# Expert layers: the first matrix as three matmuls on high and low parts

## The diff under test

The weights W1 get a high part W1h, written by a ScalarE copy into the type fp32r, and a low part W1l = W1 - W1h, which GpSimd writes over W1. The transposed rows get the same two parts, the high one by ScalarE, the low one by VectorE. The first matrix of a tile becomes high x high + high x low + low x high, three fp32r matmuls that add up in one PSUM bank. The ScalarE copies and the GpSimd subtracts run at the start of each expert part.

```diff
--- before.py
+++ after.py
@@ -1038,7 +1038,9 @@
 
     def head(sb, ps, sem):
         W2 = sb("w_out_T", [P, E, FC, D])
-        s_w2 = sem("w_out")
+        W1h = sb("w_in_T_hi", [D, E, NW, FF], F32R)
+        W1l = W1.bitcast(F32R)
+        s_w2, s_wh, s_wl, s_xh = (sem(n) for n in ("w_out", "weights_hi", "weights_lo", "rows_T_hi"))
         pr = sb("probs", [P, NT, E])
         gt = sb("greater", [P, NT, E, E])
         eq = sb("equal", [P, NT, E, E])
@@ -1072,7 +1074,7 @@
         ej_f = sb("expert_of_tile_f", [1, NS_T])
         ej = sb("expert_of_tile", [1, NS_T], I32)
         Xg = sb("rows_gathered", [P, NGB, D])
-        XT = sb("rows_T", [D, 2, P])
+        XTh, XTl = (sb(f"rows_T{n}", [D, 2, P], F32R) for n in ("_hi", "_lo"))
         Hd = sb("hidden", [P, 2, FF])
         Rl = sb("relu", [P, 2, FF]) if gated else None
         HT = sb("hidden_T", [P, 2, FC, P])
@@ -1150,6 +1152,9 @@
             pool.tensor_copy(lane[:], lane_i[:])
             pool.tensor_copy(part_f[:], part_i[:]).then_inc(s_const, 1)
             clear(pool, old)
+            for e in range(E):
+                pool.wait_ge(s_wh, e + 1)
+                pool.tensor_tensor(W1l[:, e], W1[:, e], W1h[:, e].bitcast(F32), ALU.subtract).then_inc(s_wl, 1)
 
             def gather(j):
                 wait(pool, s_xp, j - NGB + 1)
@@ -1202,9 +1207,10 @@
                 pe.wait_ge(s_xt, j + 1)
                 wait(pe, s_act, j - 1)
                 for n in range(NW):
-                    last = pe.matmul(Hb[n][j % 2][:], XT[:, j % 2, :],
-                                     W1[:, bass.ds(expert[j], 1), n, :].rearrange("p e f -> p (e f)"), start=True,
-                                     stop=True)
+                    for i, (x, wx) in enumerate(((XTh, W1h), (XTh, W1l), (XTl, W1h))):
+                        last = pe.matmul(Hb[n][j % 2][:], x[:, j % 2, :],
+                                         wx[:, bass.ds(expert[j], 1), n, :].rearrange("p e f -> p (e f)"),
+                                         start=(i == 0), stop=(i == 2))
                 last.then_inc(s_h, 1)
 
             def hidden_T(j):
@@ -1225,7 +1231,7 @@
 
             rows_T(0)
             rows_T(1)
-            pe.wait_ge(s_w, 16 * E)
+            pe.wait_ge(s_wl, E)
             pe.wait_ge(s_w2, 16 * E)
             pe.wait_ge(s_ej, 2)
             hidden(0)
@@ -1240,13 +1246,22 @@
                     output(j - 1)
 
         def scalar(act):
+            act.wait_ge(s_w, 16 * E)
+
+            def weights_hi(e):
+                act.activation(W1h[:, e], W1[:, e], ACT.Copy).then_inc(s_wh, 1)
+
+            for e in range(2):
+                weights_hi(e)
             act.wait_ge(s_dve, 2)
             act.activation(pr[:], pr[:], ACT.Exp).then_inc(s_exp, 1)
+            for e in range(2, E):
+                weights_hi(e)
 
             def rows_T(j):
                 act.wait_ge(s_xp, j + 1)
                 wait(act, s_h, j - 1)
-                act.activation(XT[:, j % 2, :], Xb[:], ACT.Copy).then_inc(s_xt, 1)
+                act.activation(XTh[:, j % 2, :], Xb[:], ACT.Copy).then_inc(s_xh, 1)
 
             def hidden(j):
                 act.wait_ge(s_h, j + 1)
@@ -1353,6 +1368,10 @@
                 wait(dve, s_tp, j - 1)
                 dve.tensor_tensor(Hd[:, j % 2, :], Hb[1][j % 2][:], Rl[:, j % 2, :], ALU.mult).then_inc(s_act, 1)
 
+            def rows_T_lo(j):
+                dve.wait_ge(s_xh, j + 1)
+                dve.tensor_tensor(XTl[:, j % 2, :], Xb[:], XTh[:, j % 2, :].bitcast(F32), ALU.subtract).then_inc(s_xt, 1)
+
             def hidden_T(j):
                 dve.wait_ge(s_tp, j + 1)
                 wait(dve, s_yp, j - 1)
@@ -1364,9 +1383,13 @@
                     dve.wait_ge(s_sc[j % NYB], scattered(j - NYB))
                 dve.tensor_copy(Yr[:, j % NYB, :], Yb[:]).then_inc(s_yr, 1)
 
+            rows_T_lo(0)
+            rows_T_lo(1)
             if gated:
                 gate(0)
             for j in range(NS_T + 1):
+                if j + 2 < NS_T:
+                    rows_T_lo(j + 2)
                 if gated and j + 1 < NS_T:
                     gate(j + 1)
                 if j < NS_T:
```

## The computation

```python
# layer 0, on layer-normed rows; topk_vals are softmax probabilities, K = 2 of 8 experts
for eid in range(8):
    w = sum(where(idx == eid, vals, 0), axis=-1)
    h = gelu(x_flat @ w1[eid].T)          # 128 -> 512
    out = out + w[:, None] * (h @ w2[eid].T)   # 512 -> 128

# layer 1: gated, weights of the two choices rescaled to sum 1
g = einsum('td,efd->etf', xt, Wg)         # 128 -> 512
u = einsum('td,efd->etf', xt, Wu)         # 128 -> 512
h = relu(g) * u
out = einsum('te,etd->td', combine, einsum('etf,edf->etd', h, Wd))
```

## Baseline

| what | value |
| --- | --- |
| time, median of 3 runs | 1710.11 us (1704.49 to 1711.82) |
| the profiled execution's own time | 1703.17 us, span 1701.4 us |
| mean granted TensorE clock | 0.889 of full speed |
| busy share of the span: TensorE / VectorE / ScalarE / GpSimd | 79% / 68% / 49% / 50% |
| loop of layer 0, stretch 400 to 515 us: busy TensorE / GpSimd | 101.96 / 71.43 us of 115 us, clock 0.96 |
| loop of layer 1, stretch 1545 to 1677 us: busy TensorE / GpSimd | 127.14 / 72.17 us of 132 us, clock 0.98 |
| a GpSimd f32 subtract-like operation of 128 x 1024 (line 1748, state-space stage) | 2365 ns mean |

### Profiler output for the unedited kernel

One profiled execution on the slowest core, in us unless ns is written; L12 is line 12 of the kernel. 1 busy time (PEld: TensorE's weight loads), 2 busy tenths in 40 slices (PEclk: granted clock), 3 DMA queues, 4 the chain that ended last, 5 costly groups with the idle time before them and its releaser, 6 DMA issues. The chain is left out here.

```text
span 1701.4 us, 28320 instructions
## 1 busy us (share of the span) xinstructions
PE 1338.8 (79%) x8134; PEld 1035.4 (61%) x8134; DVE 1149.0 (68%) x2491; ACT 842.1 (49%) x1961; POOL 852.8 (50%) x983
## 2 busy tenths in 40 slices
PE   5999999556882799999999999545787774526994
PEld 4888888454661699999999998311232222224663
DVE  5777774654336576676767766679999986974444
ACT  4777775522321466666666766474554541311221
POOL 4555553323664566665656665413667662033552
PEclk9999999767996799999999999866999996557997
DMA  3222221420112100000000000100000002020113
GB/s 84 64 68 63 64 67 33 105 75 25 45 40 77 35 22 19 19 21 17 21 17 17 21 18 1 33 0 1 0 1 0 0 0 99 1 75 22 37 39 89
DMA packets 91971, 61.07 MB, mean 36 GB/s; under 512 B 13554, under 2 KB 86135, under 8 KB 91888
## 3 DMA queue, kind: packets, MB, share of 16 engines
q1 hardware_dynamic: 86320, 50.60, 10.8%
q0 software_dynamic: 4992, 9.32, 2.1%
q10 hardware_dynamic: 576, 0.13, 0.0%
HBM read 43.19 MB, written 17.73 MB: 36 GB/s over the span
## 5 line engine op out<-in xcount | busy, mean ns | idle before, releaser
L633 POOL TENSOR_TENSOR x_probs<-x_probs,x_recip_den 128x578 f32<-128x578 f32 (+1 forms) x192 | 213.6, 1112 | 227.7 <-DVE x_recip_den L541 227.7
L1748 POOL TENSOR_TENSOR ss_states_c<-ss_states,ss_c_rows 128x1024 f32<-128x1024 f32 x64 | 151.3, 2365 | 94.6 <-DVE ss_states L1716 86.3
L1666 PE MATMUL ss_y_ps<-ss_states_c,all_ident 128*128 128x512 f32 x256 | 135.1, 653 | 45.6 <-POOL ss_states_c L1748 36.6
L310 PE MATMUL x_probs_T_ps<-all_ident,x_probs 128*96 128x128 f32 (+2 forms) x1152 | 158.9, 274 | 10.8 <-DVE x_probs_T_lo L560 4.2
L560 DVE TENSOR_TENSOR x_probs_T_lo<-x_probs_T_ps,x_probs_T_hi 97x768 fp32r<-97x768 f32 x128 | 122.4, 956 | 48.7 <-ACT x_probs_T_hi L424 46.1
L424 ACT ACTIVATE x_probs_T_hi<-x_probs_T_ps 97x768 fp32r<-97x768 f32 x128 | 103.8, 811 | 101.7 <-PE x_probs_T_ps L310 101.7
L310 PEld LDWEIGHTS x_probs_T_ps<-all_ident,x_probs 128*96 128x96 f32 (+2 forms) x1152 | 133.9, 136 | 26.0 <-issue 11.8
L1716 DVE TENSOR_TENSOR_SCAN ss_states<-ss_decay,ss_drive 128x1024 f32<-128x1024 f32 x64 | 146.0, 2282 | 0.0
L415 ACT ACTIVATE x_probs<-x_scores,x_neg_max 128x289 f32<-128x289 f32 x256 | 125.6, 499 | 4.5 <-DVE x_neg_max L534 3.2
L323 PE MATMUL x_values_ps<-x_probs_T_hi,x_ctx_rows_hi 96*128 96x256 f32 (+1 forms) x384 | 119.1, 310 | 1.2 <-DVE x_probs_T_lo L560 0.8
L275 PE MATMUL x_keys_T_ps<-all_QT,all_M 128*128 (+1 forms) x768 | 108.8, 287 | 13.0 <-PEq L735 6.6
(11 more groups left out here) (433 smaller groups left out, 3590.2 us busy)
## 6 DMA issues: line engine op xcount, KB each, us to landing
x_ctx_rows<-in_ctx SPq DMA_DIRECT2D x64, 96.0 KB
kv_a<-x_normed_rows SPq DMA_DIRECT2D x64, 96.0 KB
x_ctx_rows<-kv_a SPq DMA_DIRECT2D x64, 96.0 KB
moe1w_w_in_T<-in_moe_w_in_T SPq DMA_DIRECT2D x8, 512.0 KB, 6.9
x_ctx_rows<-in_ctx SPq DMA_DIRECT2D x64, 32.5 KB
kv_b<-x_normed_rows SPq DMA_DIRECT2D x64, 32.5 KB
x_ctx_rows<-kv_b SPq DMA_DIRECT2D x64, 32.5 KB
moe0w_w_in_T<-in_moe_w_in_T SPq DMA_DIRECT2D x8, 256.0 KB, 4.4
```

The lines of the kernel that those rows point to most:

```text
L310: last = pe.transpose(Tp[0:rows[c], o // 512, o % 512:o % 512 + P], Pr[:, par(j), r, cols[c]:cols[c] + rows[c]], w["ident"][:])
L633: pool.tensor_tensor(Pr[:, par(j)], Pr[:, par(j)], RD[:, par(j), :].rearrange("p (r o) -> p r o", o=1).to_broadcast([P, 2, KEYS]), ALU.mul ...
L1666: last = pe.matmul(Yp[:, h, :], w["ident"][:], HC[:, i % 2, h, :], start=(n == 0), stop=(n == NS - 1))
L1748: pool.tensor_tensor(HC[:, i % 2], H[:, i % 2], both(cs[:, i % 2, :]), ALU.mult).then_inc(s_hc, 1)
```

## On the chip

The kernel now needs 0.63% more time.

The changed kernel takes 1718.11 us (median of 9 runs, 1713.32 to 1726.16), the kernel before 1706.67 us (9 runs, 1703.3 to 1711.82). The ratio is 1.0063, 95% interval 1.0046 to 1.0081: slower by 0.6%, where 1693 us had been forecast. The profiled execution of the changed kernel took 1726.16 us, its span is 1724.4 us and its granted TensorE clock 0.877. It is the slowest of the nine, and 8.7 us of its distance to the trace of before arise ahead of the first expert part, where the two programs do not differ.

A forecast was written before the change was run, and what follows sets the result against it. The prediction took TensorE to bound layer 1's tiles and GpSimd to limit layer 0's gain: about 15 us plus 3 us, less a microsecond or two for jitter, 1710 - 17 = 1693 us, range 1682 to 1706.

The forecast's parts named there:

- what is added is mostly hidden: Expert parts: second row eviction (about 0.3 us) hidden one tile ahead, layer 1's GpSimd subtracts (some 19 us) in 30 us idle.
- The matmul's own price: First matrix of a tile: fp32r passes at 0.21 to 0.24 us, 1.28 to 1.41 us a tile instead of 1.71 us.
- TensorE has nearly no idle time in layer 1: Layer 1's tile loop: 3.30 us a tile taken as TensorE's pace, so six single passes gain 12 to 17 us in 39 tiles.
- GpSimd's floor: Layer 0's tile loop: a gather and a scatter per tile need about 2.6 us of GpSimd, close under the 2.85 us tile.
- the 3 us: Gain counted for layer 0's loop, where the matmul step alone would give 6 to 8 us but GpSimd limits it.
- The named way to the other side: Both layers: longer ScalarE-VectorE chain makes TensorE wait 0.5 us a tile, ending near 1722 us; slower had chance 0.07.

## Afterwards

### Why the prediction was wrong

The change made the kernel 0.6% slower, 1718.1 against 1706.7 us, because the weight split slows the routing by 16 us, and the three matmuls, worth 14 us with the subtracts left out and eight gather buffers instead of six, bring only some 7 us with six. Together that is 9 us of the 11.4 us; the rest is within the interval of the measured ratio, 0.46% to 0.81% or 8 to 14 us.

**What failed most: "what is added is mostly hidden".** The prediction saw that GpSimd sits idle for 30 us while VectorE works out the routing, and put eight subtracts of 2.4 us there for nothing. GpSimd's time is indeed free, but VectorE's is not: the routing is a chain mostly of VectorE instructions that ends in the first gather. Beside the subtracts its operations of 1024 elements on two operands took, in layer 1, 3.24 to 3.42 us instead of 1.22 us, and the routing 5.0 us more in layer 0 and 11.3 us more in layer 1. With the split alone added to the f32 kernel the time was 1724.3 us against 1708.2 us, 16.1 us more; with the subtracts alone left out of the changed kernel it was 1700.7 us, and the routing of both layers back to its old length within 0.1 us, with ScalarE's copies still running. So the subtracts' cost is shown, in both directions.

Which instructions waited, and for how long, fits a lock (the later instruction stands until the other engine's has ended) better than a shared bandwidth. In layer 1 the operations that read two operands from SBUF each took about 2.1 us more, near the length of one subtract (2.34 us at the least). In layer 0, where a subtract is half as long (1.26 us at the least), the same operations took only 0.95 to 1.06 us more. These are the subtracts of the changed kernel (min/median/max ns):

```profile
L1157 POOL TENSOR_TENSOR moe0w_w_in_T<-moe0w_w_in_T,q_w_in_T_hi x8: 1262/1773/2239, 376.7 to 390.7; 128x512 fp32r<-128x512 f32 x8
L1157 POOL TENSOR_TENSOR moe1w_w_in_T<-moe1w_w_in_T,moe_w_in_T_hi x8: 2344/2844/3325, 1527.8 to 1549.6; 128x1024 fp32r<-128x1024 f32 x8
```

And these are two of the operations beside them in layer 0, 1.22 to 1.23 us each before the change:

```profile
383.03 2.17 DVE L1295 TENSOR_TENSOR q_greater<-q_probs 128x1024 f32<-128x1024 f32 x1
385.12 2.28 DVE L1296 TENSOR_TENSOR q_equal<-q_probs 128x1024 f32<-128x1024 f32 x1
```

A reduction with one operand, beside the same subtracts, kept its 1.22 us. The Trainium skill's page "SBUF — State Buffer", section "Who interferes with whom", says that a VectorE instruction with two SBUF inputs contends with a GpSimd instruction that reads SBUF, that operations with a scalar in a two-port mode do too, and that the later one blocks until the earlier one is done, while a reduction never contends. The traces agree: from 1.22 to 3.4 us for two inputs, from 0.27 to 1.05 us for the scalar comparison (whether it runs in a two-port mode no run here shows), 1.22 us unchanged for the reduction. The kernel before showed little of this: in its state-space stage a VectorE product of 1024 elements takes 1.22 us (line 1709) with GpSimd products of the same width around it, but one of that product's inputs lies in PSUM. A sign of it stood in that trace all the same: a VectorE subtract of 384 elements with both inputs in SBUF (line 571) took 0.56 us in the median and up to 0.97 us, the longest of them beside GpSimd's instructions.

**The matmul's own price was right.** The prediction put a pass of an fp32r matmul of 512 columns at 0.21 to 0.24 us, scaled from passes of 290 columns, and a tile of layer 1 at 2.85 us. With eight gather buffers instead of six the changed kernel's tiles of layer 1 take 2.85 us, one like the other, and the f32 kernel's 3.16 us. The 0.31 us between them are the low end of the gain of 0.30 to 0.43 us a tile that was forecast. That 2.85 us itself was met is partly luck: it stands at the end of a subtraction from 3.30 us a tile, which was not TensorE's pace.

**The step from "TensorE has nearly no idle time in layer 1" to a tile whose whole length is TensorE's work was wrong.** The prediction took 3.30 us a tile for TensorE's work (128.6 us over 39 tiles; the steps from one row transpose to the next are 3.36 us in the mean of the last 36). But with eight gather buffers the same f32 tiles take an even 3.16 us. The mean held two paces: of these 36 steps, 16 took at least 0.15 us longer than the even pace before the change, and 21 after it (one and three of them at the start, where the kernels with eight buffers are as slow). Over the 36 steps that is 7.1 us above the even pace before, and 15.2 us after. What the long steps wait for is a ring: six gather buffers, and GpSimd issues the gather of tile j+6 only behind the scatter of tile j. In the changed kernel the turn with the slowest landing reads so (timeline, layer 1):

```profile
1639.36 0.28 DVE L1384 COPY moe_rows_out<-moe_out_ps 128x128 f32<-128x128 f32 x1
...
1640.44 1.02 POOL L1167 DMA_INDIRECT moe_out<-moe_rows_out,moe_scatter_rows  x1 [0.53 <-issue]
...
1641.77 0.98 POOL L1161 DMA_INDIRECT moe_rows_gathered<-moe_in,moe_gather_rows  x1 [0.31 <-issue]
...
1645.97 0.33 PE L1203 MATMUL moe_rows_T_ps<-all_ident,moe_rows_gathered 128*128 128x128 f32 x1 [0.66 <-DMA moe_rows_gathered<-moe_in,moe_gather_rows]
...
1646.82 0.49 PE L1211 MATMUL moe_hidden_ps<-moe_w_in_T_hi,moe_rows_T_hi 128*128 x1 [0.52 <-issue]
```

From the start of the eviction of a tile's output to the issue of the gather behind its scatter go 2.4 us, and the landing takes, over layer 1 of the changed kernel:

```profile
DMA to landing us min/median/max: 2.4/2.5/4.2
```

So that gather has landed 4.8 us after the eviction at best, and 6.6 us at worst. With eight buffers the transpose that uses it came 10.68 us after the eviction at the even pace of 2.85 us. With six it comes two tiles sooner, 10.68 - 2 x 2.85 = 4.98 us: the median landing just meets that, slower ones stop TensorE, and the tile's first matmul then starts some 0.5 us later still. A landing just in time is too late as well. Past the first six tiles of layer 1, a step is longer than the even pace by about what its gather's landing lacks of 0.9 us ahead of the transpose (landings and starts taken from the two traces), and by more where the next gather is late. Before the change a tile whose gather landed 0.40 us ahead took a step of 3.63 us, one at 0.63 us took 3.41 us, one at 1.00 us took 3.16 us; after it 0.04 us ahead gave 3.68 us, 0.47 us gave 3.24 us, 0.91 us gave 2.85 us. At the f32 pace the room is 5.61 us (11.93 us with eight buffers, less 2 x 3.16 us). So even there the median landing left less than 0.9 us, but fewer gathers were late, and by less. A faster TensorE thus used up the room that the ring had, and the gain in layer 1's loop was 4 us instead of 12 to 17 us. With two more buffers and nothing else changed, the changed kernel went to 1688.6 us and the kernel before to 1686.7 us.

**Layer 0: GpSimd's floor was right, the 3 us were not seen.** The prediction counted a gain of only 3 us here, because GpSimd needs 2.6 us a tile (a gather of 0.97 us, a scatter of 1.02 us, 0.30 us of issue behind each). The loop took 124.3 us after and 122.9 us before, with some 4 us between two traces of the same loop code; with eight buffers 105.1 and 106.5 us. The 2.6 us are 101 us for 39 tiles, so there was little for the matmuls to win even with more buffers. The prediction had no term for the ring here either, and it held this loop too: two more buffers took 16 us off it with the f32 matmuls and 19 us with the three, against 8 and 15 us in layer 1.

**The named way to the other side did not happen.** It was a TensorE that waits 0.5 us a tile for the second, VectorE part of the row eviction. Such waits add up to 0.7 us in layer 0 and 0.8 us in layer 1 (us in total, times, longest):

```profile
PE q_hidden_ps L1211 <- DVE q_rows_T_lo L1373: 0.7, 1, 0.7
...
PE moe_rows_T_ps L1203 <- DVE moe_rows_T_lo L1373: 0.8, 1, 0.8
```

And with eight buffers, the second eviction still in the kernel, the tiles of layer 1 run at an even 2.85 us. That the time landed near the 1722 us given for this way is a coincidence.

With both losses removed, subtracts left out and eight buffers, the kernel took 1672.75 us, close to the 1672 us that the two terms give as a sum. What stays open is how the low weights would best be made without the collision; no kernel that makes them in another place was run. The stall of about 0.5 us behind a late gather was counted, but its cause was not separated, nor was that of the 0.9 us.

### What to carry to other kernels

An engine's idle time is free only if what it would do there leaves the engine on the critical chain alone: look at what the chain's instructions read, and from where, before a second engine is put beside them. When the mean pace of a loop lies above the pace of its undisturbed turns, look at the single turns first: the difference belongs to something other than the engine that looks busy, and making that engine faster takes away the room that hid it. Count how long a buffer is away (eviction, scatter, gather, landing at its slowest) against the turns that the ring leaves for it.

### What the runs showed of the hardware

- VectorE's operations of 1024 f32 elements, both operands in SBUF, went from 1.22 to 3.24-3.42 us beside GpSimd subtracts of 1024 f32 elements, and to 2.17-2.28 us beside subtracts of 512. The subtracts of 1024 elements took 2.34 us at the least and 3.33 us at the most. A reduction over as many elements kept 1.22 us.
- A GpSimd gather of 128 rows of 512 bytes busies GpSimd for 0.97 us and lands 2.4 to 4.2 us after issue, 2.5 us in the median (layer 1 of the changed kernel).
- Going from six to eight gather buffers, 1 KB more per partition, was worth 21 us to the f32 kernel and 30 us to the changed one, more than the 14 us that the three matmuls gave at best.
